# Layer norm of all rows ahead of the row loop, dense values divided on ScalarE, 74-row products, hinted loops

## The chip, the cores and the metric

One core of one Trainium2 chip. The metric is the device time of the kernel in microseconds (us); lower is better.

## The reference

An audio tower of one layer on `x` of 32 x 2048 x 64 (f32). Three parts follow each other, each on 32 rows of 512 tokens with 64 features:

```python
h = sum(xr * softmax(xr @ W, axis=-2), axis=-2)       # 4 frames pooled to a token
h = h + attn(layernorm(h))                            # linear attention across the 32 rows
h = h + ffn(layernorm(h))                             # product-key memory, row by row

# ffn for one row (512 tokens), 8 heads, 64 + 64 half keys, 4096 values a head
q = (x @ Wq) * 64 ** -0.5
sim = x @ Wq_pk against pk_keys                       # two sides of 64 scores a head
kv_scores, indices = softmax of the 16 best of score_i + score_j, and their numbers
k = sum(kv_scores * keys_table[indices]);  v = sum(kv_scores * values_table[indices])
out = softmax(causal(q @ k.T)) @ v, heads joined, @ Wo
```

The third part, 32 rows of it, is nearly the whole time.

## The kernel before, in words

Five instruction streams are written by hand, one for each engine; they meet only at semaphores. Stage A pools the frames, stage B does the attention across rows and leaves `h` in `tokens` (the first 8192 columns of `arena`). SyncE then stores `h` to the DRAM tensor `kept`, from which ScalarE's queue loads it row by row (`load_row`), once for the layer norm and once for the sum at the end.

Stage C is a loop over rows. Five of the eight heads are "dense": their k and v come from a product with the whole table of 4096 entries. For each row there are 5 x 32 = 160 steps `c`. In step `c` TensorE makes a chunk of score sums (`sum_scores`, L764, in two alternating banks), ScalarE takes the exponential (`exponentials`, L1070), VectorE zeroes what lies below the token's limit, two chunks at a time (`select`, L1544), and TensorE multiplies the table chunk by it, eight steps later (`mix_dense`, two L780 matmuls). `sum_scores` of step `c` waits for the exponential of step `c - 2`. The other three heads are gathered: GpSimd issues 192 gathers a row (L561), ScalarE weighs each (`weigh`, L1081), VectorE adds them up (L1525, L1527).

Everything else hangs beside these steps at numbers written in tables: `beside(k, c, ...)` in each stream. In row k it holds the sums of row k, the preparation of row k + 1 (layer norm, side scores, choice of the best 16 on VectorE, look-up), and up to step 160 the attention of row k - 1: for each of 32 pairs of token block and head TensorE's `similarities` (L824, L826), VectorE's row maximum (L1632), ScalarE's exponential (L1105), transposes and product with v. An engine takes its work strictly in the written order, so a wait for one item holds all that stands behind it. TensorE's small jobs share one bank, `MISC`, which must be copied out before the next (`use_misc`).

What the change touches:

- `layer_norm(k + 1, 0)` stands on VectorE at step 10 and part 1 at step 13 (L1360 to L1375); `norm` on ScalarE at step 11 takes the square root (L1023). PE's `transpose_tokens` follows at step 15.
- `finish_dense` (L1612, L1615) on VectorE at steps 41, 73, 105, 137 and 169 (step 9 of the next row): it divides a dense head's k into `kt` and its v into `v_dense`, both 64 x 512 out of PSUM. PE transposes `v_dense` at `VALUES` (L790, four 64 x 128 blocks) and ScalarE copies the result into `vv` (L1093).
- `score_sides` (L718, eight a row, at steps 17, 19, 44, 46, 71, 73, 98, 100) and `project_queries` (L723, four a row, at steps 138, 140, 144, 146) contract over the 64 features; `score_pair` (L751) contracts over 74 rows, because ten rows of `norm_rows` below the features hold each token's limits.
- Row 0 and row 31 are written apart; rows 1 to 30 are a loop of 15 rounds with two rows each, on each engine for itself.
- If a check of the dense sums of a head fails, `repair` does this head anew with gathers.

## Time and profile before

| | |
|---|---|
| median of 3 runs | 10735.32 us (10724.72 to 10749.18) |
| the profiled execution's own time | 10732.8 us |
| its span, first to last instruction | 10731.0 us |
| granted TensorE clock, mean | 0.908 |
| TensorE, VectorE, ScalarE busy | 85%, 81%, 64% |

The profile is one execution. "Busy" is the time in which an engine works on an instruction; the row loop begins at about 1050 us and ends at about 10600 us. The clock is the share of full speed that TensorE was granted, 1.0 or 0.5 at a time.

### The profile page before, as it was taken

How to read it: one execution, taken by the hardware profiler on the slowest of the kernel's cores; microseconds unless marked ns; L12 is line 12 of the kernel's file. 1: busy time of each engine (PE TensorE's matmuls, PEld its weight loads, DVE VectorE, ACT ScalarE, POOL GpSimd, SP SyncE). 2: the span in 40 equal slices, each digit the busy share in tenths (PEclk: the TensorE clock that was granted, in tenths of full speed). 3: DMA queues.
4: the chain of work that ended last, by engine and by line, in shares of the span. 5: the costliest groups of instructions: out<-in, count | busy, mean ns of one | idle time of the engine just before them, and what ended most of it. 6: DMA issues, size and time to landing. Idle time of an engine off the chain costs nothing.

```text
span 10731.0 us, 172186 instructions
## 1 busy us (share of the span) xinstructions
PE 9131.6 (85%) x31892; PEld 4576.2 (43%) x31892; DVE 8736.3 (81%) x31482; ACT 6834.6 (64%) x16396; POOL 7127.2 (66%) x6264
## 2 busy tenths in 40 slices
PE   3464899888989999998999899999989899998499
PEld 3452344444444444444444444444444444444245
DVE  6535988888888888888888888888888888888574
ACT  1111677677777776776777677777667677776375
POOL 2001777777777777777777777777777777776573
PEclk6555999999999999999999999999999999999698
DMA  1001555555555555555555455555555555555352
GB/s 46 20 0 43 134 129 125 121 129 123 129 124 128 124 125 124 126 125 123 126 123 130 122 129 122 126 126 125 126 123 127 122 126 123 128 124 120 74 132 64
DMA packets 755310, 1210.80 MB, mean 113 GB/s; under 512 B 154544, under 2 KB 552048, under 8 KB 754000
## 3 DMA queue, kind: packets, MB, share of 16 engines
q1 hardware_dynamic: 527696, 777.11, 29.3%
q0 software_dynamic: 198656, 407.24, 16.3%
q10 hardware_dynamic: 27648, 12.60, 0.6%
q8 instruction: 380, 6.23, 0.3%
q14 instruction: 930, 7.62, 0.3%
HBM read 1124.78 MB, written 71.63 MB: 111 GB/s over the span
## 4 chain that ended last, share of the span: by engine, by line
PE 43%; DVE 29%; DVEq 10%; issue 9%; POOL 4%; ACT 3%; DMA 1%; ACTq 0%; POOLq 0%; SPq 0%
PE ps L780 18%; DVE arena L1544 6%; PE ps L764 5%; PE ps L824 5%; POOL arena L561 4%; DVE arena L1379 3%; PE ps L849 3%; DVEq L1481 2%; PE ps L718 2%; DVE arena L1525 2%; PE ps L837 2%; DVE onehot L1474 2%; DVE arena L1527 2%; DVE onehot L1483 1%; DVE neg_max L1632 1%
## 5 line engine op out<-in xcount | busy, mean ns | idle before, releaser
L561 POOL DMA_INDIRECT arena<-keysvals,rows x6144 | 6984.5, 1137 | 3048.6 <-issue 2412.3
L780 PE MATMUL ps<-arena,table 128*128 128x512 f32 x10240 | 5468.9, 616 | 13.7 <-DVE arena L1544 6.4
L1070 ACT ACTIVATE arena<-ps 128x512 f32<-128x512 f32 x5120 | 3078.8, 602 | 1757.9 <-PE ps L764 1627.8
L1544 DVE SCALAR_TENSOR_TENSOR arena<-arena 128x1024 f32<-128x1024 f32 x2560 | 3112.8, 1218 | 384.2 <-ACT arena L1070 335.5
L1081 ACT ACTIVATE arena<-arena,weight 128x128 f32<-128x128 f32 x6144 | 2702.0, 502 | 140.2 <-DVE arena L1527 91.3
L780 PEld LDWEIGHTS ps<-arena,table 128*128 128x128 f32 x10240 | 2012.7, 199 | 1027.8 <-issue 847.8
L764 PE MATMUL ps<-cells,pick 120*128 120x512 bf16 x5120 | 2019.7, 395 | 390.7 <-ACT arena L1070 316.9
L764 PEld LDWEIGHTS ps<-cells,pick 120*128 120x128 bf16 x5120 | 566.6, 111 | 1509.5 <-issue 1493.6
L824 PE MATMUL ps<-arena 64*128 64x128 f32 (+3 forms) x2048 | 875.1, 509 | 290.5 <-ACT arena L1105 287.9
L849 PEld LDWEIGHTS ps<-arena 128*128 128x128 f32 x5120 | 759.2, 198 | 512.7 <-issue 512.6
L1105 ACT ACTIVATE arena<-ps,neg_max 128x128 f32<-128x128 f32 (+3 forms) x1024 | 529.4, 517 | 678.1 <-DVE neg_max L1632 647.9
L824 PEld LDWEIGHTS ps<-arena 64*128 64x128 f32 x2048 | 318.6, 195 | 1068.8 <-issue 1067.3
L1632 DVE TENSOR_REDUCE neg_max<-ps 128x1 f32<-128x128 f32 (+3 forms) x1024 | 496.2, 485 | 332.4 <-PE ps L826 329.5
L849 PE MATMUL ps<-arena 128*128 128x64 f32 x5120 | 708.3, 271 | 1.1
L1525 DVE TENSOR_REDUCE arena<-arena 128x64 f32<-128x1024 f32 x384 | 465.7, 1213 | 38.5 <-ACT arena L1081 38.5
L837 PE MATMUL ps<-ident,arena 128*128 128x128 f32 x2560 | 482.2, 289 | 1.0 <-ACT arena L1115 1.0
L1115 ACT COPY arena<-ps 128x128 f32<-128x128 f32 (+3 forms) x1024 | 465.7, 455 | 0.9 <-PE ps L837 0.9
L1527 DVE TENSOR_REDUCE arena<-arena 128x64 f32<-128x1024 f32 x384 | 463.8, 1208 | 0.0
L1474 DVE TENSOR_TENSOR onehot<-onehot 128x448 f16<-128x448 f16 (+2 forms) x1164 | 344.0, 295 | 102.7 <-issue 6.9
L1379 DVE MATCH_REPLACE8 arena<-top,arena 128x64 f32<-128x64 f32 x2056 | 403.4, 209 | 2.8 <-issue 2.4
L718 PE MATMUL ps<-w_side,norm_rows 64*128 64x512 f32 x512 | 299.3, 666 | 92.4 <-ACT arena L1037 91.5
L1044 ACT COPY code_wide<-codes 128x864 f16<-128x864 f16 x384 | 352.4, 918 | 17.4 <-DVE onehot L1483 17.4
(202 smaller groups left out, 8496.7 us busy)
## 6 DMA issues: line engine op xcount, KB each, us to landing
table<-tables SPq DMA_DIRECT2D x640, 512.0 KB
cells<-split_i SPq DMA_DIRECT2D x320, 768.0 KB
arena<-keysvals,rows POOLq DMA_INDIRECT x6144
cells<-split_j SPq DMA_DIRECT2D x960, 64.0 KB
rsum_wide<-rsums SPq DMA_DIRECT2D x160, 256.0 KB
split_i<-parts SPq DMA_DIRECT2D x320, 96.0 KB
split_j<-parts SPq DMA_DIRECT2D x160, 192.0 KB
arena<-x SPq DMA_DIRECT2D x32, 512.0 KB, 3.8
```

The costliest lines, as they stand in the source:

```text
L561: pool.indirect_dma_start(gathered[:, n % SLOTS, s, :], None, keysvals[:, :], bass.IndirectOffsetOnAxis(ap=rows[:, k.odd, b, at:at + 1], a ...
L764: nc.tensor.matmul(ps[:, U + c % 2, :], pick[:, at % 2].rearrange("x j i -> x (j i)"), cells[:, half, at // 2, :], start=True, stop=True). ...
L780: nc.tensor.matmul(ps[:, bank, :], table[:, n % 2, c % PIECE, :], ring[:, c // SEL % RING, c % SEL, :], start=(c % CH == 0), stop=(c % CH ...
L824: nc.tensor.matmul(ps[:, SIM, 0:w], qt[half, h // 2, b * P:w], kt[half, k.odd, h // 2, 0:w], start=True, stop=False)
L837: last = nc.tensor.transpose(ps[:, PT, j * P:(j + 1) * P], probs[:, s % 2, j * P:(j + 1) * P], ident[:])
L849: last = nc.tensor.matmul(ps[:, O, h * E:(h + 1) * E], probs_t[:, s % 2, j * P:(j + 1) * P], vv[:, k.odd, j, h, :], start=(j == 0), stop=( ...
L1070: nc.scalar.activation(ring[:, c // SEL % RING, c % SEL, :], ps[:, U + c % 2, :], ACT.Exp).then_inc(c_expo, 1)
L1081: last = nc.scalar.mul(weighed[:, :, s], gathered[:, n % SLOTS, s, :], weight[:, k.odd, b, g, s:s + 1])
L1379: nc.vector.match_replace(out=left[(slice(None),) + at], imm_value=LOWEST, in_to_replace=largest[(slice(None),) + at][:, 0:8], in_values=v ...
L1525: red(kk[:, b, g + 1, :], src, AX.X, ALU.add)
L1527: red(vv[:, k.odd, b, D + g, :], src, AX.X, ALU.add).then_inc(c_added, 1)
L1544: nc.vector.scalar_tensor_tensor(out=e, in0=e, scalar=1.0, in1=e, op0=ALU.is_ge, op1=ALU.mult, accum_out=dense_sum[:, m:m + 1]).then_inc(c ...
```

## The change

1. **Layer norm.** After stage B all 32 rows are normalised at once, in four parts of 8 rows (128 x 2048 elements each): VectorE takes the mean and subtracts it, ScalarE squares, VectorE sums, ScalarE takes the root, VectorE the reciprocal, GpSimd multiplies, SyncE stores to a second DRAM tensor `kept_ln`. `load_row` loads the normalised row straight into `normed2`. In the row loop `layer_norm` and `norm` are gone. GpSimd's first gathers and ScalarE's row 0 wait for all four stores; the first row's load waits for the first store.
2. **Dense values.** `finish_dense` on VectorE keeps only k. A new `take_values` on ScalarE copies v undivided out of PSUM, in the same step; `transpose_values` on ScalarE divides as it copies out: four multiplications, each by a column of `rsum_tok`, in place of one copy. `settle` on VectorE writes `rsum_tok`, one small copy for each of the four token blocks.
3. **74 rows.** `w_side` and `wq_s` get ten zero rows, and the twelve small products contract over all 74.
```diff
+            nc.gpsimd.memset(w_side[E:E + AUG], 0.0)
+            nc.gpsimd.memset(wq_s[E:E + AUG], 0.0)
+            nc.gpsimd.memset(norm_rows[E:E + AUG], 0.0)
...
             sp.dma_start(kept.rearrange("r p c -> p r c"), arena[:, 0:8192].rearrange("x (r c) -> x r c", r=R)
                          ).then_inc(b_kept, 16)
             sp.wait_ge(b_kept, 16)
+            for t in range(PARTS):
+                sp.wait_ge(ln_made, t + 1)
+                sp.dma_start(kept_ln[t * PART:(t + 1) * PART].rearrange("r p c -> p r c"),
+                             centred[:, t].rearrange("x g e -> x (g e)").rearrange("x (r c) -> x r c", r=PART)
+                             ).then_inc(ln_kept, 16)
+                sp.wait_ge(ln_kept, 16 * (t + 1))
...
+            for t in range(PARTS):
+                pool.wait_ge(ln_rstd, t + 1)
+                nc.gpsimd.tensor_tensor(centred[:, t], centred[:, t],
+                                        token_std[:, t].unsqueeze(2).to_broadcast([P, PART * NB, E]), ALU.mult
+                                        ).then_inc(ln_made, 1)
+            pool.wait_ge(ln_kept, 16 * PARTS)
...
-                nc.tensor.matmul(ps[:, MISC, :], norm_rows[0:E, k.odd, b * P:(b + 1) * P],
+                nc.tensor.matmul(ps[:, MISC, :], norm_rows[:, k.odd, b * P:(b + 1) * P],
                                  w_side[:, s * 512:(s + 1) * 512], start=True, stop=True).then_inc(c_side_ps, 1)
...
-                nc.tensor.matmul(ps[:, MISC, :], wq_s[:, g * P:(g + 1) * P], norm_rows[0:E, k.odd, :],
+                nc.tensor.matmul(ps[:, MISC, :], wq_s[:, g * P:(g + 1) * P], norm_rows[:, k.odd, :],
...
-            with act.Fori(0, R // 2 - 1) as k2:
+            with nc.Fori(0, R // 2 - 1, engines=[mybir.EngineType.Activation], hint_back_edge=True) as k2:
...
+            def take_values(k, hd, first):
+                vals = slice(E, P) if hd % 2 == 0 else slice(0, E)
+                act.wait_ge(c_mm, k.count(STEPS, 2 * PIECE + CH * (hd + 1)))
+                if hd > 0 or not first:
+                    act.wait_ge(c_vt_ps, k.count(D, hd))
+                nc.scalar.copy(v_dense[vals, :], ps[vals, ACC + (k.odd + hd) % 2, :]).then_inc(c_vals, 1)
...
-                nc.scalar.copy(vv[:, k.odd, :, hd, :], ps[:, MISC, 0:256].rearrange("x (b d) -> x b d", b=NB)
-                               ).then_inc(c_vt_sb, 1)
+                for b in range(NB):
+                    last = nc.scalar.mul(vv[:, k.odd, b, hd, :], ps[:, MISC, b * E:(b + 1) * E],
+                                         rsum_tok[:, k.odd, b, hd:hd + 1])
+                last.then_inc(c_vt_sb, 1)
...
-                for part in range(2):
-                    if more and c == KEEP - 5 + 3 * part:
-                        layer_norm(k.plus(1), part)
...
-                tt(kt[keys, k.odd, hd // 2, :], ps[keys, bank, :], rsum_wide[keys, :], ALU.mult)
-                if hd > 0 or not first:
-                    dve.wait_ge(c_vt_ps, k.count(D, hd))
-                tt(v_dense[vals, :], ps[vals, bank, :], rsum_wide[vals, :], ALU.mult).then_inc(c_dense, 1)
+                tt(kt[keys, k.odd, hd // 2, :], ps[keys, bank, :], rsum_wide[keys, :], ALU.mult).then_inc(c_dense, 1)
```

On VectorE, at steps 9 to 14 of the first row of a round, the program before has this (L1612 and L1615 are `finish_dense`, L1365 to L1375 the first part of the layer norm, L1544 `select`):

```order
L1612 TENSOR_TENSOR arena<-ps,rsum_wide 64x512
L1614 ISA
L1615 TENSOR_TENSOR v_dense<-ps,rsum_wide 64x512
L1364 ISA
L1365 TENSOR_REDUCE ln<-row_ln 128x4
L1367 TENSOR_SCALAR ln<-ln 128x4
L1369 TENSOR_TENSOR normed<-row_ln,ln 128x256
L1371 TENSOR_TENSOR sq<-normed 128x256
L1373 TENSOR_REDUCE ln<-sq 128x4
L1375 TENSOR_SCALAR ln<-ln 128x4
L1542 REGISTER_ALU
L1544 SCALAR_TENSOR_TENSOR arena,dense_sum<-arena 128x1024
```

and the changed one has this at the same place (L1603 is `select`, L1671 the half of `finish_dense` that is left, L1584 and L1586 the sums over gathered rows):

```order
L1671 TENSOR_TENSOR arena<-ps,rsum_wide 64x512
L1601 REGISTER_ALU
L1603 SCALAR_TENSOR_TENSOR arena,dense_sum<-arena 128x1024
L1583 REGISTER_ALU
L1584 TENSOR_REDUCE arena<-arena 128x64
L1586 TENSOR_REDUCE arena<-arena 128x64
```

Seven instructions have gone from between `finish_dense` and the next `select`.

On ScalarE, at steps 10 to 13 of the same row, before (L1070 `exponentials`, L1023 `norm`, L1093 `transpose_values`):

```order
L1070 ACTIVATE arena<-ps 128x512
L1022 REGISTER_ALU
L1023 ACT_TABLE_LOAD
L1023 ACTIVATE ln<-ln 128x4
L1067 REGISTER_ALU
L1069 REGISTER_ALU
L1070 ACT_TABLE_LOAD
L1070 ACTIVATE arena<-ps 128x512
L1092 ISA
L1093 COPY arena<-ps 128x4x64
```

and now, from step 9 on (L1109 `exponentials`, L1120 `weigh`, L1143 `take_values`, L1133 `transpose_values`):

```order
L1143 COPY v_dense<-ps 64x512
L1106 REGISTER_ALU
L1108 REGISTER_ALU
L1109 ACTIVATE arena<-ps 128x512
L1120 ACTIVATE arena<-arena,weight 128x128
L1109 ACTIVATE arena<-ps 128x512
L1106 REGISTER_ALU
L1108 REGISTER_ALU
L1109 ACTIVATE arena<-ps 128x512
L1131 REGISTER_ALU
L1133 ACTIVATE arena<-ps,rsum_tok 128x64 x4
```

The root and both table loads are gone; a copy has come in at step 9, and one copy has become four multiplications.

## Rows read from the trace of the kernel before

**Rows 1.** The page's first part: busy us, share of the span, instructions.

```profile
PE 9131.6 (85%) x31892; PEld 4576.2 (43%) x31892; DVE 8736.3 (81%) x31482; ACT 6834.6 (64%) x16396; POOL 7127.2 (66%) x6264
```

**Rows 2.** Windows: length; busy PE, PEld, DVE, ACT, POOL; PEclk, DMA, GB/s.

```profile
2000.00:8000.00 6000.00, 5447.74 (x18988) 2625.85 (x18986) 5226.59 (x19583) 4241.34 (x10297) 4433.72 (x3898) 0.95 0.52 125
3692.71:3701.78 9.07, 5.24 (x17) 2.02 (x16) 8.65 (x15) 5.90 (x12) 3.29 (x3) 1.00 0.07 17
3701.78:3714.50 12.72, 12.72 (x40) 5.29 (x41) 3.85 (x10) 10.61 (x28) 9.98 (x10) 1.00 0.89 195
3718.03:3862.24 144.21, 131.29 (x469) 64.35 (x466) 133.91 (x595) 98.07 (x252) 113.74 (x101) 0.95 0.50 123
3913.48:3966.83 53.35, 52.90 (x195) 26.21 (x193) 44.93 (x92) 44.26 (x101) 42.28 (x37) 1.00 0.57 136
3666.49:3682.18 15.69, 7.99 (x14) 2.54 (x14) 8.93 (x16) 4.29 (x10) 8.56 (x9) 0.62 0.65 171
3968.01:3977.28 9.27, 6.06 (x13) 2.24 (x13) 8.42 (x15) 5.35 (x12) 3.64 (x4) 0.83 0.80 183
```

**Rows 3.** Waits, 2000 to 8000 us: total us, times, longest.

```profile
ACT arena L1105 <- DVE neg_max L1632: 410.6, 227, 4.0
ACT ln L1023 <- DVE ln L1375: 54.0, 20, 3.0
```

**Rows 4.** Groups by line, 2000 to 8000 us: busy, mean ns; idle before.

```profile
L1023 ACT ACT_TABLE_LOAD x20 | 25.7, 1283 | 0.4
L1365 DVE TENSOR_REDUCE ln<-row_ln 128x4 f32<-128x256 f32 x20 | 8.4, 420 | 0.6
L1615 DVE TENSOR_TENSOR v_dense<-ps,rsum_wide 64x512 f32<-64x512 f32 x101 | 69.6, 689 | 1.4
L1093 ACT COPY arena<-ps 128x256 f32<-128x256 f32 x101 | 39.2, 388 | 0.0
L1081 ACT ACTIVATE arena<-arena,weight 128x128 f32<-128x128 f32 x3888 | 1710.6, 503 | 61.8 <-DVE arena L1527 52.0 <-DMA arena<-keysvals,rows 9.7
```

**Rows 5.** Timeline around steps 11 to 14: ScalarE, then TensorE; idle before.

```profile
3697.59 0.21 ACT L1023 ACTIVATE ln<-ln 128x4 f32<-128x4 f32 x1 [2.57 <-DVE ln L1375]
3699.85 0.38 PE L764 MATMUL ps<-cells,pick 120*128 120x512 bf16 x1 [1.79 <-ACT arena L1070]
```

**Rows 6.** Timeline of TensorE: step 146 of row 0, with L723.

```profile
1288.92 0.38 PE L764 MATMUL ps<-cells,pick 120*128 120x512 bf16 x1
...
1290.09 1.12 PE L723 MATMUL ps<-norm_rows,wq_s 64*128 64x512 f32 x2
1291.15 0.39 PE L764 MATMUL ps<-cells,pick 120*128 120x512 bf16 x1
```

**Rows 7.** TensorE, step 155 of row 0, with L751 over 74 rows.

```profile
1300.19 0.38 PE L764 MATMUL ps<-cells,pick 120*128 120x512 bf16 x1 [0.19 <-ACT arena L1070]
...
1301.27 1.02 PE L751 MATMUL ps<-norm_rows,w_pair 74*128 74x512 f32 x2
1302.13 0.38 PE L764 MATMUL ps<-cells,pick 120*128 120x512 bf16 x1
```

**Rows 8.** Timeline at a loop's back edge: ScalarE, then TensorE.

```profile
3679.35 0.60 ACT L1070 ACTIVATE arena<-ps 128x512 f32<-128x512 f32 x1 [7.48 <-issue]
...
3680.09 0.59 PE L764 MATMUL ps<-cells,pick 120*128 120x512 bf16 x1 [4.60 <-ACT arena L1070]
```

**Rows 9.** Groups by line, first 900 us.

```profile
L529 POOL TENSOR_TENSOR arena<-arena 128x1024 f32<-128x1024 f32 x32 | 75.0, 2343 | 305.4 <-ACT arena L987 305.4
L1278 DVE TENSOR_REDUCE arena<-arena 128x32 f32<-128x2048 f32 x4 | 9.1, 2286 | 0.3
```

**Rows 10.** DMA issues: size, median us from issue to landing.

```profile
kept<-arena SPq DMA_DIRECT2D x1, 4096.0 KB, 13.6
row_ln<-kept ACTq DMA_DIRECT2D x32, 128.0 KB, 4.7
```

**Rows 11.** Waits, 9850 to 10150 us, where one head is repaired.

```profile
ACT arena L1141 <- PE ps L810: 127.9, 1, 127.9
```

More of the change, by code:

```diff
@@ L64 @@
 READERS = 4
+PARTS = 4
+PART = R // PARTS
 ATTEND = NB * H
@@ L324, in build @@
         c_dense = sem("c_dense")
+        c_vals = sem("c_vals")
         c_vt_ps = sem("c_vt_ps")
@@ L478, in _ @@
             row(Row(0), True, True)
-            with sp.Fori(0, R // 2 - 1) as k2:
+            with nc.Fori(0, R // 2 - 1, engines=[mybir.EngineType.SP], hint_back_edge=True) as k2:
                 row(Row(1, k2), False, True)
@@ L576, in _ @@
             row(Row(0), True)
-            with pool.Fori(0, R // 2 - 1) as k2:
+            with nc.Fori(0, R // 2 - 1, engines=[mybir.EngineType.Pool], hint_back_edge=True) as k2:
                 row(Row(1, k2), True)
@@ L705, in transpose_tokens @@
             def transpose_tokens(k):
-                pe.wait_ge(c_normed, k.count(1, 1))
+                pe.wait_ge(c_ln_in, k.count(16, 16))
                 pe.nop(nofuse=True)
@@ L776, in mix_dense @@
                     pe.nop(nofuse=True)
+                    pe.wait_ge(c_vals, k.count(D, hd - 1))
+                    pe.nop(nofuse=True)
                 if c % SEL == 0:
@@ L784, in transpose_values @@
             def transpose_values(k, hd):
-                pe.wait_ge(c_dense, k.count(D, hd + 1))
+                pe.wait_ge(c_vals, k.count(D, hd + 1))
                 pe.nop(nofuse=True)
@@ L954, in _ @@
             row(Row(0), True, True)
-            with pe.Fori(0, R // 2 - 1) as k2:
+            with nc.Fori(0, R // 2 - 1, engines=[mybir.EngineType.PE], hint_back_edge=True) as k2:
                 carry_misc(Row(1, k2))
@@ L1011, in _, with square_tokens, deviation, load_row @@
                                        ).then_inc(b_qt_sb, 1)
-            act.wait_ge(done_b, 3)
+            def square_tokens(t):
+                act.wait_ge(ln_centred, t + 1)
+                if t >= 2:
+                    act.wait_ge(ln_var, t - 1)
+                nc.scalar.activation(centred_sq[:, t % 2], centred[:, t], ACT.Square).then_inc(ln_squared, 1)
+            def deviation(t):
+                act.wait_ge(ln_var, t + 1)
+                nc.scalar.activation(token_std[:, t], token_var[:, t], ACT.Sqrt).then_inc(ln_std, 1)
+            square_tokens(0)
+            for t in range(1, PARTS):
+                square_tokens(t)
+                deviation(t - 1)
+            deviation(PARTS - 1)
             act.wait_ge(b_kept, 16)
-            def load_row(k, dst, landed):
+            def load_row(k, dst, src, landed):
                 act.dma_start(dst.rearrange("x b e -> x (b e)"),
-                              kept[bass.ds(k.index, 1), :, :].rearrange("r p c -> (r p) c")).then_inc(landed, 16)
-            def norm(k):
-                act.wait_ge(c_var, k.count(1, 1))
-                nc.scalar.activation(ln2[:, 1], ln2[:, 0], ACT.Sqrt).then_inc(c_std, 1)
+                              src[bass.ds(k.index, 1), :, :].rearrange("r p c -> (r p) c")).then_inc(landed, 16)
             def transpose_tokens(k):
@@ L1145, in beside @@
                 if more and c == 0:
-                    load_row(k.plus(1), row_ln[:], c_ln_in)
-                if more and c == KEEP - 4:
-                    norm(k.plus(1))
+                    load_row(k.plus(1), normed2[:], kept_ln, c_ln_in)
                 if more and c == KEEP + 1:
@@ L1169, in beside @@
                             split_pair(k.plus(1), hd, part)
+                    if c == CH * (hd + 1) + LAG + 1:
+                        take_values(k, hd, first)
                     if c == VALUES[hd] + 1:
@@ L1195, in _ @@
             repaired = repaired_heads(act)
-            load_row(Row(0), row_ln[:], c_ln_in)
-            norm(Row(0))
+            act.wait_ge(ln_kept, 16)
+            load_row(Row(0), normed2[:], kept_ln, c_ln_in)
             transpose_tokens(Row(0))
@@ L1346, in _, with token_means, token_vars, token_rstds @@
                            pooled[:, :, b, bass.ds(lo, HD)], ALU.add)
-            drain().then_inc(done_b, 3)
+            drain().then_inc(done_b, 2)
+            def token_means(t):
+                src = arena[:, t * PART * NB * E:(t + 1) * PART * NB * E].rearrange("x (g e) -> x g e", e=E)
+                red(token_mean[:, t], src, AX.X, ALU.add)
+                drain()
+                ts(token_mean[:, t], token_mean[:, t], 1.0 / E, None, ALU.mult)
+                drain()
+                tt(centred[:, t], src, wide(token_mean[:, t], [P, PART * NB, E], 2), ALU.subtract
+                   ).then_inc(ln_centred, 1)
+            def token_vars(t):
+                dve.wait_ge(ln_squared, t + 1)
+                red(token_var[:, t], centred_sq[:, t % 2], AX.X, ALU.add)
+                drain()
+                ts(token_var[:, t], token_var[:, t], 1.0 / E, EPS, ALU.mult, ALU.add).then_inc(ln_var, 1)
+            def token_rstds(t):
+                dve.wait_ge(ln_std, t + 1)
+                nc.vector.reciprocal(token_std[:, t], token_std[:, t]).then_inc(ln_rstd, 1)
+            token_means(0)
+            for t in range(1, PARTS):
+                token_means(t)
+                token_vars(t - 1)
+                if t > 1:
+                    token_rstds(t - 2)
+            token_vars(PARTS - 1)
+            token_rstds(PARTS - 2)
+            token_rstds(PARTS - 1)
             drain().then_inc(c_mm, 2 * PIECE)
@@ L1704, in _ @@
             row(Row(0), True, True)
-            with dve.Fori(0, R // 2 - 1) as k2:
+            with nc.Fori(0, R // 2 - 1, engines=[mybir.EngineType.DVE], hint_back_edge=True) as k2:
                 row(Row(1, k2), False, True)
```

69 lines of the change are left out of this document (28 added, 41 removed).

## The prediction

> **What bounds the kernel now.** I read the page's busy shares first, then windows of one row, then the waits and the timeline at the places where TensorE stands still. No engine is full: TensorE 9131.6 us of 10731.0, VectorE 8736.3, ScalarE 6834.6 [rows 1]. In the middle of the row loop GpSimd issues 3898 gathers in 6000 us; at 192 a row that is 20.3 rows of 296 us, and TensorE's 5447.74 us make 268 of them, VectorE's 5226.59 us 257 [rows 2]. So some 28 us a row are TensorE standing still, and only these and TensorE's own work can be won. I marked the steps of one row by the starts of the L764 matmul. Who sets the pace changes along the row, and the windows [rows 2] show it:
>
> - steps 11 to 14 (3692.71 to 3701.78): TensorE 5.24 of 9.07 us, VectorE 8.65. TensorE waits.
> - steps 15 to 22 (3701.78 to 3714.50): TensorE 12.72 of 12.72, VectorE 3.85. TensorE sets the pace.
> - steps 24 to 98 (3718.03 to 3862.24): VectorE 133.91 of 144.21, TensorE 131.29. With the small gaps between its many short instructions VectorE is full; its row maxima come late, ScalarE waits for them (410.6 us in the 6000 [rows 3]) and TensorE for ScalarE. VectorE sets the pace.
> - steps 126 to 157 (3913.48 to 3966.83): TensorE 52.90 of 53.35, VectorE 44.93. TensorE again.
> - the end of a round of the loop, step 159 to step 2 (3666.49 to 3682.18): 15.69 us, with TensorE busy 7.99 at a mean clock of 0.62. The same four steps between the two rows of a round (3968.01 to 3977.28) take 9.27 us.
>
> **Layer norm out of the loop.** At step 11 ScalarE loads the root's table, waits 2.57 us for VectorE, takes the root, loads the exponential's table again, and TensorE's L764 then waits 1.79 us for the late exponential [rows 5]. The wait recurs in every row: 54.0 us in 20 [rows 3], and each load is 1283 ns [rows 4]. What goes: on ScalarE 2 x 1.28 + 0.21 = 2.8 us, and the wait; on VectorE five passes over 256 elements like L1365's 0.42 [rows 4] and three tiny ones of about 0.2 each, some 2.7 us, about 2.0 of it in these steps. What then sets steps 11 to 14: TensorE's 5.24; VectorE's 8.65 - 2.0 - 0.69 (the value half of `finish_dense`, L1615 [rows 4]) = 6.0; ScalarE's 5.90 - 2.8 + the new copy and multiplications (1.3, below) = 4.4. Between 9.07 - 6.0 = 3.1 and 9.07 - 5.24 = 3.8 us are won; I take 3.4, in each of the 31 rows that prepare a next one. No later stall takes it over: VectorE waits for TensorE in the window behind it. `transpose_tokens` now waits for a load of 4.7 us [rows 10] issued fifteen steps earlier.
>
> **74 rows.** Step 146 of row 0 holds a product over 64 rows: from L764 to L764 1291.15 - 1288.92 = 2.23 us [rows 6]. Step 155 holds the same work with 74 rows: 1302.13 - 1300.19 = 1.94 [rows 7]. So 0.29 us each, twelve a row. This counts where TensorE sets the pace: the two at steps 17 and 19 and the four from 138 to 146 fully. The other six stand where VectorE is late or nearly so; I count two of them. 8 x 0.29 = 2.3 us a row (bounds 6 and 12: 1.7 and 3.5). The Trainium skill (TensorEngine Tiling (Array Packing), Key Properties) says that a change of tiling mode drains TensorE; these two rows agree, since it is the 64-row form that costs more. By the rule the attention's 64-row products between them would go on paying, and the sum stays as it is.
>
> **Dense values.** VectorE loses 0.69 us at five steps and gains a copy of five columns in each of four `settle`s; its price is under the 0.42 of a 256-element pass [rows 4], I take 0.2. In the stretch where VectorE sets the pace lie the heads of steps 41, 73 and 105: 3 x (0.69 - 0.2) = 1.5 us a row. The head of step 9 is in the layer norm's sum, that of 137 is free. ScalarE gains a copy of 64 x 512 (about 0.6, as L1615 takes 0.69 on the other engine) and four multiplications in place of one copy of 0.388 (L1093 [rows 4]). The nearest row for them is L1081, 0.503 for twice the elements from SBUF [rows 4]: above, 4 x 0.503 - 0.39 = 1.6; below, the four together cost the old copy, 0. I take 0.7, since half the elements are moved and neighbours overlap. So 1.3 us a head, 6.5 us a row more on ScalarE, at most 11. It has room: 98.07 of 144.21 busy where VectorE is late, 44.26 of 53.35 where TensorE is full [rows 2]. The cover is thin only at steps 137 to 143; I charge 0.3. Net 1.2 us a row. Queued behind each new copy are the exponentials; TensorE would wait for them if ScalarE fell two steps behind.
>
> **Clock.** Each stall taken away lets TensorE keep its clock; in the window of the back edge it was 0.62, in the 6000 us 0.95 [rows 2]. I take 0.5 us a row beside what the windows already contain.
>
> Per row 3.4 + 2.3 + 1.2 + 0.5 = 7.4 us; x 31 = 229 us.
>
> **Back edge.** At the jump ScalarE has nothing to wait for and yet begins its next exponential only 7.48 us later; TensorE waits 4.60 for it [rows 8]. Against the boundary without a jump the four steps cost 15.69 - 9.27 = 6.4 us more. 15 rounds have 14 jumps back: 90 us, if the hint works (below, 0). The Trainium skill (Runtime: NRT & Kernel Launch, Instruction fetch mechanics) says that a taken branch to a target outside the two blocks held must fetch before it goes on; the 7.48 us agree in kind. It does not say whether a hint that stands a whole round, some 590 us, ahead of the jump still serves. The jumps over `repair` carry no hint and stay.
>
> **Before the loop.** The old way: the store of 4096 KB, 13.6 us, the load of a row, 4.7 [rows 10], and its norm, about 3.4 (2.7 on VectorE, the root's 0.21, gaps): 22 us. The new one: VectorE goes through parts 0, 1 and 2 before it has the first reciprocals, three times two passes and two sums, eight passes of 2.29 us (L1278 [rows 9]), with small ones about 20.5 us; GpSimd's product over 2048 elements, twice L529's 2.34 [rows 9], 4.7; the store of a quarter, estimated at 5 from the 13.6 of the whole; the load, 4.7. That is 35 us, so the first row starts 13 us later (10 to 25, the upper end if GpSimd's last product and store, some 47 us behind stage B, hold the first gathers).
>
> **Sum.** 10731 - 229 - 90 + 13 = 10425 for the span. The run's own time was 1.8 us above its span and 2.5 below the median, so 10429 for a median; I predict **10425 us**, 2.9% less. The likeliest case reaches from 10370 to 10480: the rows' gain between 5.5 and 9.2 us.
>
> **Rivals.**
>
> - *The hint does nothing* (0.17). For it: it is given once a round, and other jumps lie between. Against: the stall looks like a fetch and nothing else. 10425 + 90 = 10515.
> - *ScalarE comes late* (0.07). The new copies stand between exponentials; if half of the 6.5 us shows, 3.2 x 31 = 100: 10525. Against: its idle time above.
> - *Slower than before* (0.04): the same mechanism at its upper price. Each new ScalarE microsecond, 11 a row, holds the exponentials and TensorE: 11 x 31 = 341 against the 306 won, so 10731 + 35 = 10766. It decides once more than 306 / 341 = 0.9 of the work shows. Nothing in the windows speaks for so much.
> - *The stalls fall together* (0.13). VectorE's late maxima cost TensorE its clock as well; if each 0.69 us won at steps 41, 73 and 105 also saves a drop, and all twelve products count, the row wins 10 us: 10425 - 2.6 x 31 = 10345.
> - *A repair more or less* (0.06). In this run one head was repaired, and ScalarE waited 127.9 us in it [rows 11]. The squares now come from another engine, so a last digit, and with it a check, can fall differently: near 10290 without a repair, near 10560 with two.
> - *The likeliest case* has the rest, 0.53.
>
> The range leaves out the slower case and a changed repair: 10300 to 10540. About 0.2% (21 us) is what a measurement of this kernel can tell from no change. Faster 0.95, same 0.01, slower 0.04.
>
> **What the changed profile should show.** No table load in the row loop; steps 11 to 14 in some 5.5 us; the products over 74 rows at 1.94 us a step; the step-41 and step-110 waits for the row maximum shorter by about half a microsecond; the four steps at the jump under 10 us and ScalarE's wait "issue" there below 1 us; ScalarE busy some 4 us a row more (6.5 - 2.8); the first transposes some 13 us later. I am wrong if ScalarE's exponentials become what L764 waits for in steps 130 to 145, if the 7.48 us stay, or if the stretch 24 to 98, VectorE's, does not get shorter.

## The result, and the profile after

The changed kernel takes 10580.33 us (median of 4 runs, 10561.16 to 10593.97) against 10730.02 of the kernel before in the same session: ratio 0.9857, 95% interval 0.9836 to 0.9879. I had predicted 10425. The direction was right; 150 us were won where I had counted 306, and the time lies above my range.

First the page of the changed kernel: busy times [rows 1], then the engines' shares of the chain that ended last.

```profile
PE 9074.5 (86%) x31892; PEld 4642.3 (44%) x31892; DVE 8596.6 (81%) x31218; ACT 6894.2 (65%) x16950; POOL 7231.4 (68%) x6271
...
PE 34%; DVE 24%; POOL 15%; issue 11%; DVEq 9%; ACT 4%; DMA 2%; ACTq 0%; POOLq 0%; SPq 0%
```

In the chain of the kernel before, GpSimd (POOL) had 4%. An engine that stood in none of my terms for a row now has 15% of it.

Windows of the same row of the loop as in [rows 2]: the middle of the run; the four steps around the jump; steps 3 to 10; steps 11 to 14; step 28; steps 126 to 157.

```profile
2000.00:8000.00 6000.00, 5511.55 (x19424) 2718.04 (x19425) 5223.41 (x19765) 4362.57 (x10865) 4587.73 (x3975) 0.95 0.54 128
3644.41:3653.53 9.12, 6.14 (x13) 2.12 (x13) 8.26 (x15) 5.20 (x12) 6.98 (x8) 0.84 0.80 181
3653.53:3667.17 13.64, 9.87 (x30) 4.16 (x29) 9.72 (x30) 9.53 (x22) 3.56 (x4) 0.98 0.55 125
3667.17:3672.38 5.21, 4.96 (x17) 2.08 (x16) 5.21 (x8) 3.49 (x11) 0.94 (x1) 1.00 0.02 5
3691.94:3699.89 7.95, 2.10 (x7) 0.79 (x7) 5.47 (x42) 1.37 (x4) 6.12 (x7) 0.91 0.16 42
3883.94:3937.05 53.11, 52.38 (x196) 26.88 (x195) 44.69 (x92) 45.12 (x105) 42.43 (x35) 1.00 0.59 134
```

The stall at the jump is gone: 15.69 us became 9.12, about the 9.27 of the boundary without a jump [rows 2]. Steps 11 to 14 take 5.21 us in place of 9.07. But step 28 takes 7.95 us, with TensorE busy 2.10. In the kernel before, the same step of the same row took 1.94, with TensorE busy throughout:

```profile
3725.08:3727.02 1.94, 1.94 (x7) 0.86 (x7) 1.94 (x19) 1.56 (x5) 1.64 (x2) 1.00 0.27 65
```

The timeline of the changed kernel says who is late (ScalarE, then TensorE's L791, the L764 of before):

```profile
3698.52 0.80 ACT L1120 ACTIVATE arena<-arena,weight 128x128 f32<-128x128 f32 x2 [8.50 <-DMA arena<-keysvals,rows]
...
3699.89 0.59 PE L791 MATMUL ps<-cells,pick 120*128 120x512 bf16 x1 [5.85 <-ACT arena L1109]
```

L1120 is `weigh`. It starts on the third group of gathered rows of the table, which hasn't landed; the exponentials stand behind it on ScalarE, and TensorE behind them. Followed back, on VectorE and GpSimd:

```profile
3664.43 0.14 DVE L1633 TENSOR_SCALAR flags<-checks 1x1 int32<-1x1 f32 x1
...
3671.18 0.94 POOL L588 DMA_INDIRECT arena<-keysvals,rows  x1 [13.18 <-issue]
...
3672.43 4.06 POOL L588 DMA_INDIRECT arena<-keysvals,rows  x1 [0.31 <-issue]
3676.80 0.94 POOL L588 DMA_INDIRECT arena<-keysvals,rows  x1 [0.31 <-issue]
```

GpSimd fetches groups 0 and 1 of the next row, then waits in `repair` for VectorE's flags on the row before, and only then issues the sixteen gathers of group 2. The idle time before the first of them is put down to "issue", since the wait for the flags shows no releaser: such a label on an engine that has a wait in its program is a place to read the code.

The groups by line, 2000 to 8000 us, answer to [rows 4] (busy, mean ns; idle before and its releasers):

```profile
L588 POOL DMA_INDIRECT arena<-keysvals,rows x3975 | 4589.3, 1155 | 1412.6 <-issue 1313.0 <-ACT arena L1120 99.5
L1120 ACT ACTIVATE arena<-arena,weight 128x128 f32<-128x128 f32 x3972 | 1751.4, 504 | 319.9 <-DMA arena<-keysvals,rows 258.2 <-DVE arena L1586 61.7
L1133 ACT ACTIVATE arena<-ps,rsum_tok 128x64 f32<-128x64 f32 x416 | 96.0, 321 | 0.0
L1671 DVE TENSOR_TENSOR arena<-ps,rsum_wide 64x512 f32<-64x512 f32 x103 | 70.3, 683 | 1.3
L1143 ACT COPY v_dense<-ps 64x512 f32<-64x512 f32 x103 | 59.2, 575 | 1.0
```

The weighing's wait for its DMA grew from 9.7 us to 258.2 in this window. ScalarE's new work has the size that I gave it: a copy of 0.575, and 4 x 0.233 = 0.93 for the four multiplications (96.0 / 103 heads), less the old copy's 0.39: 1.1 us a head against my 1.3.

**Where it went, step by step.** I took each step as the time from one L791 to the next and the mean over rows 3 to 27. A row is 5.4 us shorter: steps 11 to 15 give 4.4, the round's end and start 3.2 (half of a jump), step 23 0.8, steps 32 to 40 1.2, steps 41 to 116 2.0, steps 137 to 146 0.6 and the rest 0.3; steps 4 to 10 take back 1.4 and steps 28 to 31 5.7. 5.4 x 31 = 169 us less, a start of row 0 23 us later and an end 11 us longer make 135, about the 139 between the spans (10731.0 and 10592.1). The prediction named as a sign of being wrong that steps 24 to 98, VectorE's stretch, don't get shorter. They got longer, 145.8 us in the mean against 141.9, because step 28 lies in them; with the third group fetched early (run 1 below) they take 139.0.

### The profile page after: what moved, and what is told of

The parts are those of the page before. It is cut to its first block, busy times and chain, and to the rows that moved or that the text cites. A ratio compares the mean times of both kernels' runs of the same rounds, so it can differ in the third digit from the quotient of the medians.

```text
span 10592.1 us, 172780 instructions
## 1 busy us (share of the span) xinstructions
PE 9074.5 (86%) x31892; PEld 4642.3 (44%) x31892; DVE 8596.6 (81%) x31218; ACT 6894.2 (65%) x16950; POOL 7231.4 (68%) x6271
## 4 chain that ended last, share of the span: by engine, by line
PE 34%; DVE 24%; POOL 15%; issue 11%; DVEq 9%; ACT 4%; DMA 2%; ACTq 0%; POOLq 0%; SPq 0%
POOL arena L588 14%; PE ps L809 14%; DVE arena L1603 5%; PE ps L853 4%; PE ps L791 4%; DVE arena L1437 2%; PE ps L878 2%; DVEq L1539 2%; DVE onehot L1532 2%; DVE arena L1584 2%; PE ps L866 2%; DVE onehot L1541 2%; DMA arena<-keysvals,rows 1%; DVE arena L1586 1%; DVE neg_max L1688 1%
## 5 line engine op out<-in xcount | busy, mean ns | idle before, releaser
L588 POOL DMA_INDIRECT arena<-keysvals,rows x6144 | 7072.0, 1151 | 2264.3 <-issue 2039.3
L1109 ACT ACTIVATE arena<-ps 128x512 f32<-128x512 f32 x5120 | 3082.2, 603 | 1573.7 <-PE ps L791 1535.8
L1603 DVE SCALAR_TENSOR_TENSOR arena<-arena 128x1024 f32<-128x1024 f32 x2560 | 3114.1, 1218 | 293.4 <-ACT arena L1109 278.5
L1120 ACT ACTIVATE arena<-arena,weight 128x128 f32<-128x128 f32 x6144 | 2707.7, 504 | 510.4 <-DMA arena<-keysvals,rows 401.6
L791 PE MATMUL ps<-cells,pick 120*128 120x512 bf16 x5120 | 2020.0, 395 | 389.4 <-ACT arena L1109 364.9
L791 PEld LDWEIGHTS ps<-cells,pick 120*128 120x128 bf16 x5120 | 568.8, 111 | 1276.2 <-issue 1260.6
L1584 DVE TENSOR_REDUCE arena<-arena 128x64 f32<-128x1024 f32 x384 | 465.7, 1213 | 51.5 <-ACT arena L1120 51.4
L1586 DVE TENSOR_REDUCE arena<-arena 128x64 f32<-128x1024 f32 x384 | 463.9, 1208 | 0.0
```

The costliest lines, as they stand in the source:

```text
L588: pool.indirect_dma_start(gathered[:, n % SLOTS, s, :], None, keysvals[:, :], bass.IndirectOffsetOnAxis(ap=rows[:, k.odd, b, at:at + 1], a ...
L791: nc.tensor.matmul(ps[:, U + c % 2, :], pick[:, at % 2].rearrange("x j i -> x (j i)"), cells[:, half, at // 2, :], start=True, stop=True). ...
L1109: nc.scalar.activation(ring[:, c // SEL % RING, c % SEL, :], ps[:, U + c % 2, :], ACT.Exp).then_inc(c_expo, 1)
L1120: last = nc.scalar.mul(weighed[:, :, s], gathered[:, n % SLOTS, s, :], weight[:, k.odd, b, g, s:s + 1])
L1584: red(kk[:, b, g + 1, :], src, AX.X, ALU.add)
L1603: nc.vector.scalar_tensor_tensor(out=e, in0=e, scalar=1.0, in1=e, op0=ALU.is_ge, op1=ALU.mult, accum_out=dense_sum[:, m:m + 1]).then_inc(c ...
```

## The experiments

Theory 1: the change was worth what I had counted, but the third group is tied to the flags, and in steps 8 to 28 a faster row only waits for it. Theory 2: ScalarE's added work ate the gain. Theory 3: GpSimd's issuing is the bound. Each run stands with its median of 5 or more executions and its ratio to the kernel before with the 95% interval. An interval reaches some 16 us to either side (23 for the changed kernel), so a difference under some 25 us between two kernels of the study is not clear of noise.

**1. Three groups ahead of the flags.**

```diff
-                for n in range(SLOTS - 1, GROUPS):
+                for n in range(SLOTS, GROUPS):
                     gather(k, n)
                 if more:
-                    for n in range(SLOTS - 1):
+                    for n in range(SLOTS):
                         gather(k.plus(1), n)
                 repair(pool, k, repaired, repair_head)
-                            gathered[:, SLOTS - 1, s, :], None, keysvals[:, :],
+                            repair_in[:, s, :], None, keysvals[:, :],
-WEIGH = [n * STEPS // GROUPS + s * SPELL // TOP for n in range(GROUPS) for s in range(TOP)]
+WEIGH = [15 + s * 9 // TOP if n == 1 else n * STEPS // GROUPS + s * SPELL // TOP ...
```

`repair_in` is the space of `weighed`.

> The changed kernel, but GpSimd issues the gathers of three groups of the next row, not two, ahead of the place where it waits for the repair flags (a repair takes its rows into the space of the weighed values; the weighing of group 1 starts two steps later for that). Theory 1, the gathers behind the flags: from VectorE's flags over sixteen gathers to their landing some 50 us pass, whatever the engines save in steps 8 to 28 of a row, and step 28 then waits for group 2: it grew from 1.94 to 6.63 us, and step 30 by 0.66. With group 2 fetched ahead, both go back: 5.3 x 31 = 165 us less than the changed kernel, near 10415 us (10400 to 10460), and the wait of the weighing for its DMA nearly gone from the rows of waits. Theory 2, ScalarE's new copies and multiplications (some 6.5 us a row) ate the gain and the wait at step 28 only shows where ScalarE stands still: then the time stays within 25 us of 10580 and the lateness shows at another step. Theory 3, GpSimd is the bound as a whole (192 gathers x 1.45 = 278 us of a row's 290): then the stall moves to a later group, and at most half is won, 10500 or more.

Measured: **10361.9 us** (ratio 0.9659, 0.9643 to 0.9675), 218 less than the changed kernel and below the range that theory 1 gave. Step 28 of the same row, and the weighing on the page (whole run):

```profile
3645.86:3647.80 1.94, 1.94 (x8) 0.85 (x8) 1.94 (x16) 1.57 (x5) 1.64 (x2) 1.00 0.16 36
```
```profile
L1122 ACT ACTIVATE arena<-arena,weight 128x128 f32<-128x128 f32 x6144 | 2694.1, 504 | 143.7 <-DVE arena L1588 72.5
```

Step 28 is back at 1.94 us, and over the whole run the weighing waits 70.8 us for gathered rows, against 401.6 in the changed kernel and 48.6 before. ScalarE has all of its new work still: theory 2 falls. More was won than step 28: of 8.1 us a row, steps 28 to 31 give 6.5, and steps 32 to 116 another 1.6.

**2. The same edit in the kernel before.**

> The kernel before with the same edit alone: three groups fetched ahead of the flags, the weighing of group 1 two steps later. Theory 1: before the change steps 8 to 28 were long enough to cover nearly all of the 50 us from the flags to the landed group, and the idle time of the weighing for its DMA was 48.6 us in the whole run; so at most some 50 us are won, 10680 to 10735. If fetching ahead were a gain of its own, whatever the change did, it would be the 165 us here too, 10565.

Measured: 10718.0 us (0.9988, 0.9978 to 0.9998). Fetching early is worth next to nothing without the change. With this edit in both, the change is worth 10718 - 10362 = 356 us.

**3. The layer norm back in the loop.** The changed kernel's hints, 74 rows and dense values, with the layer norm of the kernel before:

```diff
+            def layer_norm(k, part):
...
+                for part in range(2):
+                    if more and c == KEEP - 5 + 3 * part:
+                        layer_norm(k.plus(1), part)
```

> The changed kernel with the layer norm back in the row loop (table loads, VectorE's eight instructions, the old start before the loop); the hints, the 74 rows and the dense values as changed. The old prediction's sum: the layer norm out of the loop was worth 3.4 us in each of 31 rows, less a start some 8 us shorter: 10580 + 105 - 8 = 10677. Theory 1: steps 11 to 15 get 4.4 us longer and step 28 that much shorter, since the third group's landing is fixed by the flags; the time is 10565 to 10610. Under theory 2 the layer norm is worth its 4.4 in full: 10700.

Measured: **10509.5 us** (0.9792, 0.9776 to 0.9808), 71 us less than with the layer norm outside. Both expectations missed: I had thought that its gain was hidden, and it is negative. Step 28 of this kernel:

```profile
3665.98:3667.92 1.94, 1.94 (x7) 0.86 (x7) 1.94 (x19) 1.58 (x5) 1.64 (x2) 1.00 0.21 59
```

**4. Without the hints.** `pe.Fori(0, R // 2 - 1)` and so on, on all five engines.

> The changed kernel with the five row loops without the branch hint. The jump lies ahead of the flags in a row, so the wait at step 28 doesn't cover it. The prediction's term: 6.4 us in each of 14 jumps, 90 us, 10670. But in the changed kernel steps 4 to 11 of the row after the jump grew by 2.84 us a round. If that belongs to the hint (instructions fetched a little later instead of at the jump), the hints are worth 3.6 x 14 = 50 us, 10630, and those steps get shorter here; if it belongs to another part, 10670 and they stay long. If the hint did nothing, 10580.

Measured: 10671.0 us (0.9945, 0.9932 to 0.9959), 91 us more. The window of the jump:

```profile
3670.39:3686.71 16.32, 7.46 (x13) 2.46 (x13) 8.86 (x15) 4.49 (x10) 10.46 (x11) 0.71 0.75 173
```

Steps 3 to 10 then take 10.95 us (3686.71 to 3697.66), not 13.64. So the hint wins 7.2 us at the jump and gives 2.7 back just behind it: VectorE stands 2.20 us at L1612 there with nothing to wait for. Net 4.5 x 14 = 63 us by this one jump; in the mean of the jumps into rows 3 to 27 it is 7.0 less 1.9, 5.1 x 14 = 71. The pause at L1612 is there at each of the 14 jumps, 0.7 to 2.8 us long, and at none without hints. So each expectation holds in part: the time is that of the first, the shorter steps are those of the second. The largest of the other differences is step 68, 4.99 us in the mean without hints and 2.33 with them; it waits for a later group of gathers.

**5. Gaps between VectorE's selects.** The gather of 4.06 us above starts under a `select` and ends 0.8 us behind the third in a row; most gathers beside no select take 0.94. Two runs spaced the selects out:

```diff
+                if c in (13, 15):
+                    red(between[:, c - 13:c - 12], ident[:], AX.X, ALU.add)
```

> The changed kernel with work added: VectorE sums the identity matrix (128x128, one input, some 0.3 us) after the select at step 13 and after that at step 15; nothing uses the sums. In the changed kernel three selects follow each other there and one gather of GpSimd that starts under the first lasts 4.06 us in place of 0.94; with the layer norm in the loop no gather lasts over 3 us, since its instructions stand between the selects. Theory 1a: the selects hold the gather, and the third group, for which step 28 waits, lands by as much later; with a gap between them the sixteen gathers take some 21 us again, not 24.4, step 28 shrinks from 6.6 to some 3.5 us and the run takes 3 x 31 = 90 us less, 10490 (10470 to 10530), though VectorE has more to do. Rival: the long gather is a matter of GpSimd's own; then nothing is won and VectorE's 0.6 us are added, 10580 to 10600.

Measured: 10570.4 us (0.9843, 0.9825 to 0.9860). Then one long gap, `red(between[0:E], w_side[0:E], ...)` at step 13:

> The changed kernel with one long instruction added on VectorE, with one input, between the select at step 13 and that at step 15 (a sum over 64x1024 of a constant, some 1.2 us; nothing uses it). In the run with the two gaps of 0.27 us the gather was held through the gaps too (4.6 us), so a gap so short says nothing on whether the selects hold it; with the layer norm in the loop the gap was 2 to 4 us. If the selects hold it, the gather under the select at step 13 now takes under 2 us and the rest have room, the wait at step 28 shrinks by some 2.5 us, and the run takes 50 to 80 us less, 10500 to 10530. If something else holds it, it still takes 4 to 6 us and the run takes 10580 to 10620.

Measured: 10563.9 us (0.9844, 0.9826 to 0.9862). The first gather ran on through both short gaps:

```profile
3667.40 1.21 DVE L1604 SCALAR_TENSOR_TENSOR arena<-arena 128x1024 f32<-128x1024 f32 x1
3667.49 4.61 POOL L589 DMA_INDIRECT arena<-keysvals,rows  x1 [0.30 <-issue]
...
3668.54 0.27 DVE L1729 TENSOR_REDUCE between<-ident 128x1 f32<-128x128 f32 x1
3668.74 1.21 DVE L1604 SCALAR_TENSOR_TENSOR arena<-arena 128x1024 f32<-128x1024 f32 x1
```

Both expectations missed, and neither run is clear of the changed kernel's time. The spacing did part of what it was meant to do. Gathers over 2.7 us went from 29 to 13 with the short gaps (all 13 over 4 us) and to 4 with the long one (the longest 3.3 us). The fifteen spacings of the group summed to 23.4 and 23.9 us in the mean, against 24.6 in the changed kernel and the 21 expected.

What all gathers show is this. In the changed kernel, after 1400 us, the 3656 gathers that start under no select take 0.99 us in the mean, the 2206 that start under one take 1.38, and the 28 that start under the first of three selects without a gap take 3.53. In the kernel before it is 0.98 and 1.39, and three such selects never stand over a gather. So a select over a gather goes with a longer gather, and three in a row with a much longer one. How many selects lie in a group's span says less: 6.3 in 20.9 us before, 6.4 in 21.2 with the layer norm in the loop and 7.5 in 24.6 changed are the same 0.30 a microsecond, and a longer span holds more of them in any case. Long gathers also occur in the kernel with the early third group (28 over 2.7 us), and there step 28 doesn't wait for them.

**6. Each part taken back on top of the early third group.**

> The kernel with the early third group, and the layer norm back in the row loop. Step for step the kernel with the norm in the loop took 5.1 us a row more than that with the early third group and had no wait at step 28, so fetching early should do little for it: 10490 to 10510. That makes the layer norm worth 5.1 x 31 less 16 at the start = 142 us where the gathers don't wait for the flags, against the prediction's 105, and minus 71 where they do. Rival: fetching the third group early is worth its 218 us whatever else is done: 10290.

> The kernel with the early third group, with the dense values as before the change: VectorE divides keys and values, ScalarE makes one copy of the transposed values, no four small copies in the settling. The prediction priced the move at 1.2 us a row for 31 rows, 37 us: 10400. But GpSimd now issues its gathers end to end (282 us a row, 192 at 1.46), so if GpSimd is the floor, VectorE's extra 0.7 us a head shows only where it holds a gather or delays the weighing, and ScalarE's 6.5 us less may show instead: 10345 to 10375. Rival, ScalarE's share ate more than VectorE's gave: below 10340.

> The kernel with the early third group, without the branch hints. Without them the changed kernel was 91 us slower (10671 against 10580), as the prediction had it, though its trace spread 3.4 us a row over steps 159 to 1 and step 68. If the back edge costs its 6.4 us in each of 14 jumps here too: 10450. If GpSimd's gathers are the floor and issue through the jump's wait (GpSimd's own jump apart), less shows: 10400 to 10430.

> The kernel with the early third group, with the twelve small products over 64 rows again (and without the three fills of zeros ahead of the loops, about 4 us). The prediction: eight of twelve count at 0.29 us, 2.3 a row, 71 us: 10362 + 71 - 4 = 10430. The steps of the changed kernel against those before showed some 0.29 at only five or six of them: 10362 + 1.6 x 31 - 4 = 10408. What is left over between the kernel before with early third group and this family, 10718 - 10362 = 356 less 135 (norm), 92 (dense values) and 70 (hints), is 59 by difference: 10421.

And the dense values taken back in the changed kernel itself:

> The changed kernel with the dense values as before the change. With the early third group that step back costs 92 us (10362 to 10454), of which step 11 has 1.5 us a row and steps 44 to 111 the rest. Theory 1: in the changed kernel what is lost at step 11 is taken back at step 28, since the flags fix when the third group lands: 10580 + 92 - 47 = 10625, less still if more instructions between the selects let the held gather go: down to 10580. If the two changes add up simply: 10672.

```
part taken back      my term   with early third   in the changed kernel
layer norm           105 - 13  10497.1: 135       10509.5: -71
dense values         37        10454.5:  92       10547.9: -32
74 rows              71        10425.3:  63       not run
hints                90        10432.3:  70       10671.0:  91
```

(Ratios to the kernel before, in the order of the quotes above: 0.9774, 0.9738, 0.9719, 0.9710 and 0.9827; the intervals are about 0.003 wide.) The first expectation came true. The dense values' two runs missed theirs: with the early third group the step back cost 92 us, where my term gave 37 and a bound by GpSimd at most 13, and in the changed kernel it won 32 us, where I had expected anything from no change to a loss of 92. The run without hints took 10432, between its two readings, and that with the 64-row products 10425, within 5 us of two of its three.

With the early third group the parts sum to 360 us and the whole is 356. By the ratios, each to the kernel before of its own session, they are 123, 85, 55 and 64, in sum 327 against 353. Each part is known to some 25 us, so the parts add within the noise. With the flags' wait the layer norm's removal makes the kernel slower, and so does the dense values' move, the latter barely clear of noise (0.9827 against 0.9857).

**7. Is GpSimd the floor now?**

```diff
-                for s in range(TOP):
+                for s in range(TOP if k.reg is None and k.off == 0 else TOP - 1):
```

> The kernel with the early third group, where each group of a row after the first gathers 15 of its 16 rows of the table (the sixteenth keeps what the slot held, so the output is not the reference's); all else waits and runs as before. It asks whether GpSimd's 192 gathers at 1.46 us (281 us) are what a row of 282 us now takes. If they are, a row loses up to 12 x 1.46 = 17.5 us until another engine is the bound; TensorE's and VectorE's rows hold some 10 us less than 282, so 10362 - 31 x 3 to 8 us = 10110 to 10270. If they are not, only waits of the weighing for its group shrink (some 1.1 us a row now): 10330 to 10362.

Measured: 10361.9 us (0.9652, 0.9640 to 0.9665), the same as with all gathers. GpSimd now stands waiting for the weighing to free its buffers (652.2 us in the whole run, against 94.5 with all gathers), and its share of the chain is 2%:

```profile
PE 42%; DVE 33%; DVEq 10%; issue 8%; ACT 4%; POOL 2%; DMA 1%; ACTq 0%; SPq 0%; POOLq 0%
```

Theory 3 falls for this kernel; what was slow was one group's place in the queue, not the sum of the issues.

**8. No wait for the flags at all.** The flags are computed; `repair` returns at once on every engine.

> The changed kernel without the repair: the flags are still worked out, but no engine waits for them, reads them or repairs a head (one head of one row stays as the dense products gave it, so the output can differ from the reference's). GpSimd still fetches the third group last, with nothing moved. One repaired row costs some 145 us (432 us against 287) in both families. If the wait for the flags alone made step 28 wait, this kernel takes what the early third group takes less the repair: 10362 - 145 = 10217 (10190 to 10240). If the early third group won by something else in its edit (the later weighing of group 1, another buffer), it stays near 10580 - 145 = 10435. The four engines' branches past the repair, not taken, go as well: up to 30 us less in both.

> The kernel with the early third group, without the repair in the same way. Here nothing waits for the flags' group, so only the repaired row's 145 us and the branches go: 10217 (10190 to 10240), the same as the changed kernel without the repair within 30 us.

> The kernel before without the repair in the same way. Its step 28 took 1.94 us and its weighing waited 48.6 us for its groups in the whole run, so the flags' wait cost it little: 10730 - 145 = 10585, up to 40 us less for the branches and that wait (10540 to 10590). With 10217 of the changed kernel that would be 368 us for the change, near the 356 that it is worth with the early third group, against 150 with the flags' wait in place.

Measured: 10244.8, 10268.1 and 10541.4 us (0.9547, 0.9566, 0.9815). The first lies 5 us above its range, the second 28 us above, the third in its range. Step 28 of the changed kernel without the repair, the same row:

```profile
3644.17:3646.48 2.31, 2.11 (x8) 0.80 (x8) 2.31 (x19) 1.38 (x4) 1.92 (x2) 1.00 0.09 28
```

Rows 3 to 27 hold no repaired head, so they can be compared directly. A row takes 290.5 us in the changed kernel, 282.4 with the third group early, and 283.4 with no wait for the flags and nothing moved. With nothing to wait for, the third group's place makes 23 us of difference, in the other direction and not clear of noise; with the wait it makes 218. So the flags' wait is the cause, shown by two ways of taking it away. (The wait and GpSimd's branch on the flags behind it go together here; the runs don't part them.) Why a row with both edits takes 285.1 us, more than with either, stays open.

Before against changed is 296 us here, and 356 with the third group early in both; I had predicted 306. Why the two differ by 60 us is open too. In the changed kernel without the repair GpSimd leads the chain:

```profile
POOL 51%; issue 17%; PE 14%; DVE 11%; DVEq 4%; ACT 2%; DMA 1%; POOLq 0%; ACTq 0%; SPq 0%
```

That makes it a candidate for the next bound; fewer gathers were tried only in run 7, where they won nothing.

## Why the prediction was wrong, point by point

**The step that failed** is the sentence under the layer norm: "No later stall takes it over: VectorE waits for TensorE in the window behind it." I asked who waits in the next window, and not which fixed length runs beside it. The length is flags, first gather, fifteen more, landing. Worked out from the trace as means over rows 3 to 29, in us from a row's first L791, even and odd rows:

```
                      flags        to 1st gather  15 spacings   landed       weighing could start
before                16.7 / 19.5  4.2 / 7.6      20.8 / 21.0   44.3 / 50.5  46.7 / 52.2
norm in the loop      16.7 / 16.9  4.4 / 6.5      21.6 / 20.8   45.2 / 46.7  47.4 / 49.7
changed               16.7 / 18.6  4.3 / 6.6      24.4 / 24.6   48.0 / 52.5  42.3 / 43.9
```

"Landed" is the sum with the 2.5 us that the changed kernel shows from the last issue to the weighing; "could start" is where the weighing starts, for the changed kernel that of the early third group. Before, the group landed 2.1 us ahead of its use in the mean. The change moves the use forward by 6.4 us and the landing back by 2.9: 7.2 us late. Steps 28 to 31 are 6.5 longer than with the early third group. This is also why the layer norm's removal has a negative price here: it moves the use forward by 5.4, which alone would cost all but 2.6 of that, and the landing back by 4.3, 3.3 of them in the gathers that last longer under more selects. All this is arithmetic on the traces. That the selects lengthen the gathers is not shown by an experiment: it rests on which gathers are long, and the runs that spaced the selects out shortened the group by about 1 us where 3 were expected. What holds steps 32 to 116 back by 1.6 us in the changed kernel, beyond a late group at step 68 (1.1 us), stays open too.

The Trainium skill (Advanced Engine Details and Errata, GPSIMD Details) says that GpSimd shares a read and a write interface with VectorE and conflicts with VectorE's instructions that have two SBUF inputs. The select is such an instruction, and the means of 1.38 and 3.53 against 0.99 us agree. The gather of 4.61 us does not fit so simply: it ran on through two gaps of some 0.2 us in which VectorE worked with one input, and no run here shows why.

**Layer norm: 3.4 us a row.** Steps 11 to 14, for which the bounds of 3.1 and 3.8 were given, won 4.0 in the mean, and step 15 another 0.4. Taken back on top of the early third group it is worth 135 us, with the start, against my 92. The term was undersized because I stopped at step 14: between the two kernels with no wait at step 28, the one with the norm inside takes 6.3 us longer over steps 11 to 22, 1.5 of it behind step 15.

**74 rows: 2.3 us a row.** The sum was right, 63 us and some 4 for the fills against 71, but partly by luck. Of the six steps that I counted in full (17, 19, 138, 140, 144, 146) only 138 and 146 grow by the whole 0.29 when the 64-row products come back; 17 grows by 0.23, 144 and 19 by 0.1, and 140 shrinks by 0.1. Of the six of which I counted two, 44, 46, 71 and 98 grow by 0.48, 0.28, 0.30 and 0.23.

**Dense values: 1.2 us a row.** With the early third group 92 us, 3.0 a row: in the mean of rows 3 to 27 step 11 gives 1.5 and steps 44, 110 and 111 together 3.0, and others take some back. I multiplied the instruction's 0.69 us; step 11 alone gives 1.5, so there the removal saved more than its own length. I take it that this is where VectorE's lateness reaches TensorE through ScalarE; no run shows that apart. Of "the stalls fall together" this much was true. ScalarE's added work had room, as I said: in steps 130 to 145 of the row shown TensorE waits for no exponential.

**Clock: 0.5 us a row.** No run shows this term apart. The granted clock from 2000 to 8000 us is 0.95 both before and after the change, and 0.97 with the third group early; over the whole run it is 0.908, 0.904 and 0.917. In the row shown the window of the jump went from 0.62 to 0.84, and step 28 from 1.00 to 0.91.

**Back edge: 90 us.** 91 in the changed kernel, and 70 with the early third group. The stall at the jump goes as forecast, but some 2 us come back behind it, which I hadn't seen: the net at the jump is some 70 us, and that 91 met my 90 is partly luck, since the rest of it lies elsewhere, at step 68 above all. The Trainium skill (Runtime: NRT & Kernel Launch, Instruction fetch mechanics) describes the stall at a taken branch. These runs show that a hint given some 580 us ahead of the jump takes it away, and that a shorter pause on VectorE follows.

**Before the loop: 13 us.** Measured 23: row 0 starts at 1082.38 us, not 1059.46. The stages ahead of the norm end 4.2 us later (2.3 of it at the very first product, behind the three fills of zeros), the norm's own section is 16.3 longer against my 13, and the first row's preparation 2.5. GpSimd's product took 3.6 us, not my 4.7.

**The end** had no term. From the last L791 to the end it is 123.8 us before and 135.0 changed. The other kernels show 125.5 or 131.3 to 136.2, each profiled once: 134.4 in the kernel before with the early group, 125.6 in the changed one with it. So the length doesn't follow the change; what sets it stays open.

**The sum.** My 306 us stand against 296 without the flags' wait and 356 with the third group early. The sum was near, and that too is partly luck. With the third group early the layer norm gave 43 us more than its term and the dense values 55 more, the hints 20 less and the 74 rows 8 less, and the clock's 16 can't be seen. What I missed was a chain of 50 us beside the steps with 2 us to spare.

## What to carry to other kernels

Before counting a stall's removal as won, list what else must arrive by the next point of the loop, on engines off the critical path too, and work out its slack: a DMA ready 2 us before its use is the next bound of a 5 us gain. Work that can't depend on a check, a prefetch here, belongs ahead of the wait for it in its queue. When parts of a change are measured one by one, do it with the new bottleneck in place and again with it removed: here the same edit is worth -71 or +135 us. The best version that the study found is the changed kernel with the third group ahead of the flags, 10361.9 us, 3.4% below the kernel before.

## What the runs showed that I had not expected

- A gather is issued in 0.94 us when alone, and 1.25 from one to the next. Gathers that start under one of VectorE's two-input selects of 1.22 us take 1.38 in the mean, under three in a row 3.53 and up to 4.30. At 1.46 from one to the next, GpSimd's 192 gathers fill about 280 us of a row.
- A hinted jump leaves ScalarE no fetch wait (7.48 us before [rows 8], now a wait of 3.92 for VectorE's data), and a pause of 0.7 to 2.8 us on VectorE some 10 us later.
- Adding 1.2 us a row of work that nothing uses to VectorE (the long gap of run 5) cost nothing that can be measured: 10563.9 against 10580.3.
